# Landmark sums of the first sequence on TensorE instead of VectorE, in a fused Nyström attention and BitNet feed-forward layer

**Profiler page.** One profiled execution on the slowest core, in us unless ns is written; L12 is line 12 of the kernel. 1 busy time (PEld: TensorE's weight loads), 2 busy tenths in 40 slices (PEclk: granted clock), 3 DMA queues, 4 the chain that ended last, 5 costly groups with the idle time before them and its releaser, 6 DMA issues.

```text
span 1937.1 us, 30020 instructions; the slowest of 8 cores (1917.7 to 1937.1 us)
## 1 busy us (share of the span) xinstructions
PE 1635.6 (84%) x9690; PEld 800.3 (41%) x9772; DVE 1400.8 (72%) x2064; ACT 1094.3 (56%) x1634; POOL 120.0 (6%) x163
## 2 busy tenths in 40 slices
PE   3777776899977778888579898998989989999997
PEld 1343444444444443434234343443444434444432
DVE  5874656778767767777988788788787887977820
ACT  4755354777621233436677666766666666765620
POOL 1110000000010000000000100001000000000001
PEclk9998998999988889999889999999999999998877
DMA  9629443994282345548600745807547075381613
GB/s 204 165 74 198 150 152 98 218 221 145 88 179 101 107 133 160 183 152 125 89 1 1 95 63 69 89 1 93 66 66 79 14 93 66 54 81 25 64 24 44
DMA packets 61753, 195.22 MB, mean 101 GB/s; under 512 B 6656, under 2 KB 9120, under 8 KB 56224
## 3 DMA queue, kind: packets, MB, share of 16 engines
q0 software_dynamic: 27024, 69.21, 29.8%
q1 hardware_dynamic: 34576, 124.09, 20.4%
HBM read 168.11 MB, written 77.61 MB: 127 GB/s over the span
## 4 chain that ended last, share of the span: by engine, by line
PE 54%; DVE 19%; issue 12%; ACT 8%; DMA 5%; DVEq 1%; ACTq 0%; SPq 0%; POOL 0%; POOLq 0%
PE pp L909 20%; PE pp L858 15%; PE pp L782 4%; PE pp L687 3%; PE pp L756 3%; PE pp L523 3%; DVE rs L1320 2%; DVE rs L1336 2%; DMA rs<-x 2%; ACT ag L1634 2%; ACT rs L1648 1%; DMA wr<-Wv 1%; DVE rs L1314 1%; DMA wr<-w2T 1%; DMA wr<-w1T 1%
## 5 line engine op out<-in xcount | busy, mean ns | idle before, releaser
L909 PE MATMUL pp<-wr,ag 128*128 128x512 fp8e4 x2048 | 510.2, 399 | 16.1 <-ACT rs L1648 16.1
L858 PE MATMUL pp<-rs,wr 128*128 128x512 bf16 x2048 | 485.8, 386 | 21.5 <-DVE rs L1402 10.3
L909 PEld LDWEIGHTS pp<-wr,ag 128*128 128x128 bf16 x2048 | 208.6, 102 | 291.3 <-issue 110.8
L858 PEld LDWEIGHTS pp<-rs,wr 128*128 128x128 fp8e4 x2048 | 200.5, 99 | 265.5 <-issue 51.5
L1696 ACT ACTIVATE rs<-rs,cb_sb,cw_sb 128x512 f32<-128x512 f32 x256 | 194.8, 809 | 139.0 <-DVE rs L1336 138.9
L1336 DVE TENSOR_TENSOR rs<-pp,rs 128x1024 f32<-128x1024 f32 x128 | 156.4, 1222 | 130.6 <-PE pp L858 129.8
L1658 ACT ACTIVATE hx<-rs 128x512 f32<-128x512 f32 x256 | 159.8, 629 | 53.2 <-DVE rs L1320 49.4
L1634 ACT CAST ag<-rs 128x1024 bf16<-128x1024 int16 x128 | 133.7, 1045 | 91.7 <-DVE rs L1402 81.4
L1320 DVE SCALAR_TENSOR_TENSOR rs<-rs,cw_sb 128x512 f32<-128x512 f32 x256 | 180.1, 744 | 0.0
L1314 DVE SCALAR_TENSOR_TENSOR rs<-rs,cw_sb 128x512 f32<-128x512 f32 x256 | 179.7, 743 | 0.0
L1402 DVE TENSOR_TENSOR rs<-hx,pp 128x1024 int16<-128x1024 f32 x128 | 145.5, 1212 | 26.7 <-PE pp L891 26.7
(11 more groups left out here) (159 smaller groups left out, 1754.2 us busy)
## 6 DMA issues: line engine op xcount, KB each, us to landing
wr<-w1T SPq DMA_DIRECT2D x32, 1024.0 KB, 5.1
wr<-w2T SPq DMA_DIRECT2D x32, 1024.0 KB, 5.6
rs<-x SPq DMA_DIRECT2D x32, 512.0 KB, 6.2
out<-rs SPq DMA_DIRECT2D x32, 512.0 KB, 2.8
out<-x POOLq DMA_DIRECT2D x8, 2048.0 KB, 25.5
out<-bo POOLq DMA_DIRECT2D x8, 2048.0 KB, 38.4
out<-rs POOLq DMA_DIRECT2D x64, 256.0 KB, 7.7
xq_sp<-rs SPq DMA_DIRECT2D x32, 256.0 KB, 3.8
```

What stands on the lines that cost most here:

```text
L858: ins = pe.matmul(pb[4 + 2 * (g % 2) + j], self.w1f[:, kc * DH + hc * 128: kc * DH + hc * 128 + 128], xq[:, kc], start=(kc == 0), stop=(kc ...
L909: ins = pe.matmul(self.pb[tb], self.h2q[:, hc * TT + tb * 128: hc * TT + tb * 128 + 128], self.w2f[:, hc * D + half * 512: hc * D + half * ...
```

**Timings so far.**

- median of 3 runs: 1925.41 us (1924.51 to 1925.77)
- profiled execution: its own time: 1938.69 us
- span of its slowest core, which the profile shows: 1937.1 us
- busy: TensorE, VectorE, ScalarE, GpSimd: 84%, 72%, 56%, 6% of the span
- granted TensorE clock from 0 to 120 us: 1.00
- in that stretch, slices of 20 us from 40 us on: TensorE 13.5 to 14.0, VectorE 17.0 to 17.5, ScalarE 12.8 to 15.1 us busy

**Task.**

```python
xn = layernorm(x)                                   # (16, 2048, 1024)
k, q, v = heads(xn @ Wk), heads(xn @ Wq) / 8, heads(xn @ Wv)
q_l = q.reshape(B, H, 64, 32, 64).sum(-2) / 32      # 64 landmarks: means of 32 tokens
k_l = k.reshape(B, H, 64, 32, 64).sum(-2) / 32
s1 = softmax(q @ k_l.T); s2 = softmax(q_l @ k_l.T); s3 = softmax(q_l @ k.T)
attn = merge(s1 @ (pinv6(s2) @ (s3 @ v))) @ Wo + bo
h = silu(conv1d(bitlinear(xn, w1), conv_w) + conv_b)  # activations int8, weights ternary
out = x + attn + bitlinear(h, w2)
```

**Modification.** For the first sequence, VectorE's reduction of the transposed block (a [128 x 1024] read that gives 32 sums per partition) goes. In its place, TensorE multiplies each of the eight 128x128 pieces of the bf16 block z2 with a 128x4 selector, which is 1 where the token belongs to the group, and leaves the sums in PSUM bank 7, which was idle in that stage. The eight products come ahead of the transposes of the same block and wait for the same copy. The selector rides on the load of the identity matrix. The scaling by 1/32 then reads PSUM instead of SBUF.

```diff
-        self.idb_d = self.host_const("idb", np.eye(128, dtype=BF), BF16)
+        sel = np.zeros((128, 4), dtype=BF)
+        for p in range(128):
+            sel[p, p // GRP] = 1.0
+        self.idb_d = self.host_const(
+            "idb", np.concatenate([np.eye(128, dtype=BF), sel], axis=1), BF16)
...
-        self.idb = sb("idb_sb", 128, BF16)
+        self.idsel = sb("idb_sb", 132, BF16)
+        self.idb = self.idsel[:, 0:128]
+        self.sel = self.idsel[:, 128:132]
...
-        sp.dma_start(out=self.idb, in_=self.idb_d).then_inc(S["idb"], 16)
+        sp.dma_start(out=self.idsel, in_=self.idb_d).then_inc(S["idb"], 16)
...
             if b < NB + 2:
+                self.pe_xl(pe, b - 2)
                 self.pe_ln_x(pe, 0, b - 2)
...
+    def pe_xl(self, pe, b):
+        S = self.S
+        pe.wait_ge(S["ln_z"], b + 1)
+        for kc in range(KC):
+            ins = pe.matmul(self.pb[7][:, kc * M + 4 * b:kc * M + 4 * b + 4],
+                            self.z2[b % 2][:, kc * 128:(kc + 1) * 128], self.sel,
+                            start=True, stop=True)
+        ins.then_inc(S["xl"], 1)
...
             self.dve_norm(ve, 0, b - 1)
-            self.dve_xl(ve, 0, b - LAG)
             self.dve_round(ve, 0, b - 1)
...
-        ve.tensor_scalar(self.xlb, self.xl, 1.0 / GRP, None, ALU.mult
+        ve.tensor_scalar(self.xlb, self.xl if s else self.pb[7], 1.0 / GRP, None,
+                         ALU.mult
                          ).then_inc(S["xlb"], 1)
```

**Outcome.** Run time stayed within half a per cent, down by 0.23%.

| | before | after |
|---|---|---|
| median | 1925.62 us (20 runs) | 1921.97 us (20 runs) |
| ratio to before, 95% interval | | 0.9977 (0.9970 to 0.9985) |
| span of the slowest core in the profile | 1937.1 us | 1918.3 us |
| TensorE, VectorE busy | 84%, 72% | 85%, 72% |

The kernel became faster by 0.15 to 0.30%, about 4.4 us (0.0023 of 1925.6). The spans differ by more than the medians because the profiled execution of before took 1938.69 us, 13 us above its median.

A forecast was written before the change was run, and what follows sets the result against it. The prediction took VectorE's chain and an almost equally long TensorE–ScalarE ring to bound the first stage, VectorE alone the late blocks. Its terms, -2.3 + 0.4 + 0.3 + 0.1 = -1.5 us, gave 1923.9 us, between 1921.0 and 1927.0.

The forecast's parts named there:

- VectorE's 1.22 us per block: First stage: the landmark sum's time on VectorE in each block; removing it shrinks the ordinary ring by about 0.24 us at most.
- a second ring through TensorE and ScalarE: First stage, ordinary blocks: from one transpose of z2 to the next, 6.77 us, almost as long as the chain through VectorE.
- Within 0.2%: Whole kernel: the outcome of a time within 0.2% of before, given chance 0.80.
- the length of TensorE's ring with the products: First stage, ordinary blocks: eight small products use up the 0.24 us of idle time; the period stays at 6.77 to 6.87 us.
- TensorE's room: Ordinary block: TensorE's idle time ahead of the second transposes, taken as 0.24 us, which the products would use up.
- eight products were priced at 0.34 us: Selector products on TensorE: 0.043 us each, taken from the landmark products, so about 0.34 us for eight.
- Nine ordinary blocks: First stage: the forecast counted eight ordinary blocks, giving 0 to +0.8 us, with +0.4 as the middle.
- Four late blocks: Blocks in which VectorE also evicts Wk: without its sum they fall from 7.41 to 6.82 us each, -2.3 us.
- Last block's products: End of the first stage: the last block's selector products stand before that end and add 0.3 us.
- Scaling: After the sums: the scaling, reading from PSUM, costs perhaps 0.1 us more, an estimate.
- The way to a slower time: First stage: at 0.1 us per small product the ring grows 0.5 us over thirteen blocks, about 1929.5 us; slower had chance 0.09.
- the wait that can't be used: TensorE's 1.87 us while ScalarE evicts the last product and makes the next z2; claimed unusable, as z2 comes only after the product.

**Why the prediction was half right.**

The main cause of the measured gain is that VectorE's landmark sum left the ring of the first stage, that is, the chain of hand-overs between the engines that one block needs before the next can follow. With the sum VectorE held that ring at 6.7 us in an ordinary block and 7.3 to 7.7 us in a late one, in which it also evicts Wk; without it TensorE holds it at about 6.5 us in both. From the third copy z2 to the last, 13 blocks, the kernel before took 90.06 us at full clock, the changed one 85.1 us (an estimate, from a core with one short dip of the clock taken out). With VectorE's sums put back beside the products they took 90.05 to 90.08 us again, and the kernel took 1.0012 (0.9994 to 1.0031) times the time of before. The whole kernel became 4.4 us faster (ratio 0.9977, 0.9970 to 0.9985).

- **Right: the mechanism.** The forecast said that VectorE's 1.22 us per block can't all be won, because a second ring through TensorE and ScalarE is nearly as long, and that the gain lies mostly in the late blocks. With neither sums nor products an ordinary block fell only from 6.7 to 6.38 us, and of the 5.0 us that the blocks gained at full clock, 3.5 came from the four late ones.
- **Wrong: the size.** The sum was -1.5 us, where the runs showed about -4.4. "Within 0.2%", the likeliest case, was missed narrowly (0.23%, with an interval of 0.15 to 0.30%). The time lies inside the range, 1921.97 us in 1921.0 to 1927.0, partly by luck: dips of the clock, which the forecast did not have, took back a part of the gain. The step that failed is the length of TensorE's ring with the products: 6.77 us of a block of before, less 0.24 us in which TensorE was idle, plus 0.34 us for the products, 6.87 us at most and 6.82 us as used. It measured 6.51 us. The 0.36 us between 6.87 and 6.51 have two pieces:
  - 0.15 us: TensorE's room was read as the 0.24 us between the recorded end of one group and the start of the next. Those ends are modelled: eight products with Wv are listed with 1.89 us, but the next group can start 1.73 us after their first. In the block of before that the forecast read they start at 55.79 us and the second transposes at 57.92 us, so TensorE had 2.13 - 1.73 = 0.40 us of room. With neither sums nor products most blocks took 6.38 us, 0.39 us less than 6.77. The row of before with that start, which lists seven of the eight products:

```profile
55.79 1.89 PE L523 MATMUL pp<-wr,hx 128*128 128x512 bf16 x7
```

  - 0.21 us: eight products were priced at 0.34 us from another group of small products (64 columns instead of 4). They take TensorE 0.24 us (57.98 - 57.74) and lengthen the ring by only 0.13 us (6.38 to 6.51), because TensorE's wait for z2 ends earlier ahead of them: 1.77 us, where it is 1.87 us ahead of transposes. Why a product starts sooner after the copy than a transpose was not tried.
- **What that did to the terms.** Nine ordinary blocks: forecast +0.4 us (for eight), measured -1.5, the other way. Four late blocks: forecast -2.3, measured -3.5. Last block's products: forecast +0.3, measured +0.13. Scaling: forecast +0.1, measured -0.43. The measured terms are those at full clock and add up to -5.3 us; with the dips left in the stage gained 3.3 us.
- **The way to a slower time did not come.** The forecast feared 0.1 us for each product; it cost 0.030 us.
- **Too strict: the wait that can't be used.** The forecast said that nothing can be done in the time in which TensorE waits for ScalarE's copy z2. That holds for work that needs this copy. The products of a block need only its own copy, which is there already while TensorE waits for the next one, and moved into that wait they cost the ring nothing: blocks of 6.38 us, and a ratio of 0.9949 (0.9932 to 0.9967) to before.
- **Against the gain work dips of TensorE's clock.** Eight products with Wv that take 1.73 us took 2.9 to 3.4 us in a dip. The profiled execution of after has one or two dips on every core, and a block with one is 1.5 to 1.8 us longer; in the kernel before, where VectorE holds the ring, it cost 1.3 to 1.4 us (91.3 to 91.5 us against 90.06 on three cores). Whether the change makes dips more frequent is open: there is one profile of each kernel, with three dips on six cores before, twelve on eight after, four with both sums and products, seven with neither, and one with the products moved, which has as much TensorE work as after.

**What to carry to other kernels.**

When the busiest engine is relieved, the next limit is a ring of hand-overs through the others; measure its length from start to start of one instruction on the engine that closes it, never from modelled ends. Work that is moved to the engine of that ring is free only where that engine waits: ask in which of its waits the input is already there, and put the work behind the last product that others wait for. Once the ring is shorter, look for the next limit again: here it was a store that ScalarE waits for. A price taken from a similar instruction of another shape should enter as a bound, and the blocks in which the old limit was worst should be reckoned one by one.

**What the runs showed of the hardware.**

- A product of a 128x128 weight with four columns took TensorE 0.24 / 8 = 0.030 us, a change of group included, where one with 64 columns took 5.44 / 128 = 0.043 us. Inside a group of eight the median from start to start is 0.025 us. The Trainium skill, "TensorE: Matmul & The Clock Gate", section "Wait — 56ns, not 53.3ns?", states that small matmuls never start closer than about 25 ns, however few their columns; the trace agrees, with a new weight load ahead of each.
- Recorded ends of matmuls are no measure of an engine's room: eight products of 512 columns are listed with 1.89 us, but the next group starts 1.73 us after their first.
- VectorE's scaling of 128x512 f32 to bf16 took 0.69 us from PSUM and 1.12 us from SBUF, in every kernel that has such a read, with GpSimd's memsets of SBUF starting 0.11 us ahead of it. The two rows of after, of the first sequence and of the second:

```profile
L1026 DVE TENSOR_SCALAR rs<-pp x1: 691/691/691, 134.8 to 134.8; 128x512 bf16<-128x512 f32 x1
L1026 DVE TENSOR_SCALAR rs<-keep x1: 1120/1120/1120, 530.8 to 530.8; 128x512 bf16<-128x512 f32 x1
```

  The forecast had the PSUM read as the dearer one. The Trainium skill, "VectorE: DVE Perf Modes", section "Why PSUM operands drop a tier", states that an operand in PSUM caps an operation at a slower mode, 1× for fp32; no run here shows the two reads without memsets beside them, and beside them the PSUM read was the faster one. The traces suggest why: the SBUF read ends 0.28 us after the first memset does, and the second memset then takes 1.23 us, where beside the PSUM read both take 0.95 us, as if the SBUF read and the memsets took turns. That the memsets are the reason is argued from these times; no run moved them.
